# The feed forward's first turn is placed behind the rotated queries' turn in TensorE's order

**Profiler page.** One profiled execution on the slowest core, in us unless ns is written; L12 is line 12 of the kernel. 1 busy time (PEld: TensorE's weight loads), 2 busy tenths in 40 slices (PEclk: granted clock), 3 DMA queues, 4 the chain that ended last, 5 costly groups with the idle time before them and its releaser, 6 DMA issues. The chain is left out here.

```text
span 2195.8 us, 54297 instructions
## 1 busy us (share of the span) xinstructions
PE 2109.6 (96%) x21396; PEld 1306.9 (60%) x21396; DVE 1943.7 (89%) x2648; ACT 1763.6 (80%) x2142; POOL 1152.2 (52%) x507
## 2 busy tenths in 40 slices
PE   7999999995999999999999999999999999999996
PEld 3333333323666666666666666666676666666663
DVE  7899999535999999999999999999999999999984
ACT  2455656784889999899998899988999989998873
POOL 2100000005767666676676676666766667666650
PEclk8999999998999999999999999999999999999998
DMA  5011200000111111111111111111111111111111
GB/s 149 25 34 34 82 6 7 2 1 25 40 40 38 51 46 34 44 37 49 50 37 43 30 49 56 34 40 30 58 50 37 34 34 55 49 40 32 40 31 29
DMA packets 54961, 87.98 MB, mean 40 GB/s; under 512 B 16373, under 2 KB 37683, under 8 KB 54707
## 3 DMA queue, kind: packets, MB, share of 16 engines
q1 hardware_dynamic: 54707, 84.46, 13.8%
HBM read 29.51 MB, written 4.19 MB: 15 GB/s over the span
## 5 line engine op out<-in xcount | busy, mean ns | idle before, releaser
L1056 POOL TENSOR_TENSOR prod_s<-qk_n,tab 128x1024 f32<-128x1024 f32 x192 | 450.4, 2367 | 506.7 <-DVE qk_n L1212 506.7
L1506 PE MATMUL pj<-wqkv_sb,xs 128*128 128x512 f32 x1152 | 568.2, 616 | 9.8 <-ACT xs L1361 4.7
L1151 POOL TENSOR_TENSOR rnorm<-ssum,minus_half 128x32 f32<-128x32 f32 x96 | 521.2, 5430 | 9.2 <-issue 7.5
L705 ACT ACTIVATE probs<-st 128x1024 f32<-128x1024 f32 (+3 forms) x320 | 273.7, 894 | 170.4 <-PE st L792 89.7
L625 DVE TENSOR_REDUCE mpart<-sc 128x1 f32<-128x512 f32 (+3 forms) x560 | 337.4, 668 | 32.3 <-PE sc L770 16.1
L1506 PEld LDWEIGHTS pj<-wqkv_sb,xs 128*128 128x128 f32 x1152 | 196.9, 191 | 169.6 <-issue 156.5
L1219 DVE TENSOR_TENSOR prod_c<-qk_n,tab 128x1024 f32<-128x1024 f32 x192 | 234.6, 1222 | 4.0 <-POOL tab L1144 0.7
L1226 DVE TENSOR_TENSOR prod_c<-prod_c,prod_s 128x1024 f32<-128x1024 f32 x192 | 234.8, 1223 | 3.3
L1200 DVE TENSOR_REDUCE ssum<-squares 128x16 f32<-128x1024 f32 x192 | 224.7, 1211 | 4.0 <-ACT squares L1372 4.0
L1515 PEld LDWEIGHTS tb<-ident,prod_c 128*128 128x128 f32 x1536 | 176.1, 141 | 84.7 <-issue 84.5
L1372 ACT ACTIVATE squares<-pj 128x1024 f32<-128x1024 f32 x192 | 196.7, 1024 | 28.2 <-PE pj L1506 25.9
(11 more groups left out here) (159 smaller groups left out, 3782.2 us busy)
## 6 DMA issues: line engine op xcount, KB each, us to landing
v_odd<-v_even SPq DMA_DIRECT2D x96, 384.0 KB, 3.5
v_odd<-v_even SPq DMA_DIRECT2D x96, 128.0 KB, 3.4
wqkv_sb<-in_L_ffn_Wqkv_dram SPq DMA_DIRECT2D x18, 512.0 KB, 3.7
q_rows<-q_parts SPq DMA_DIRECT2D x48, 96.0 KB
k_rows<-k_parts SPq DMA_DIRECT2D x9, 384.0 KB
wo_sb<-in_L_ffn_Wo_dram SPq DMA_DIRECT2D x6, 512.0 KB, 4.1
rot<-const_rot_dram SPq DMA_DIRECT2D x1, 2048.0 KB, 11.5
w_sb<-in_L_ffn_W_dram SPq DMA_DIRECT2D x6, 341.0 KB
```

Source lines behind the costliest of these rows:

```text
L705: a.activation(probs[n % 2][:, 2 * r:2 * r + 2, off:BANK], st_bank[r][:, :, off:BANK], ACT.Exp, scale=float(DK) ** -0.5).then_inc(exp_done ...
L1056: eng.tensor_tensor(dst[:, :, ::-1, :], src, table.broadcast_to([P, HEADS, 2, DIM_HEAD // 2]), ALU.mult).then_inc(sin_done[p], 1)
L1151: g.tensor_tensor(rnorm[:].rearrange("p k h -> p (k h)"), ssum[:].rearrange("p k h -> p (k h)"), minus_half[:, 0:2 * HEADS], ALU.pow).then ...
L1506: last = pe.matmul(pj[:, r * BANK:(r + 1) * BANK], xs[s][:], wqkv_sb[:, cols], start=True, stop=True)
```

**Timings so far.**

| | us |
|---|---|
| median of 3 executions | 2200.06 |
| lowest, highest | 2200.03, 2204.5 |
| the profiled execution's own time | 2197.67 |
| its span | 2195.8 |
| TensorE busy (PE) | 2109.6 (96%) |
| VectorE busy (DVE) | 1943.7 (89%) |
| ScalarE busy (ACT) | 1763.6 (80%) |
| GpSimd busy (POOL) | 1152.2 (52%) |

**Task.**

```python
def attn_layer(x, Wqkv, qs, ksc, Wo):
    qkv = x @ Wqkv
    q, k, v = jnp.split(qkv, 3, -1)
    q, k, v = (sh(q), sh(k), sh(v))
    q = l2norm(q) * qs
    k = l2norm(k) * ksc
    q = q * cos * scale + rotate_half(q) * sin * scale
    k = k * cos * inv + rotate_half(k) * sin * inv
    out = local_attention(q, k, v)
    return out.transpose(0, 2, 1, 3).reshape(b, n, INNER) @ Wo

def ffn_layer(x, g, bln, W1, b1, W2, b2):
    mu = x.mean(-1, keepdims=True)
    var = ((x - mu) ** 2).mean(-1, keepdims=True)
    xn = (x - mu) / jnp.sqrt(var + 1e-05) * g + bln
    hg = xn @ W1 + b1
    a, gate = jnp.split(hg, 2, -1)
    return a * jax.nn.gelu(gate, approximate=False) @ W2 + b2

for i in range(DEPTH):
    x = attn_layer(shift_tokens(x), Wqkv[i], q_scale[i], k_scale[i], Wo[i]) + x
    x = ffn_layer(shift_tokens(x), ln_g[i], ln_b[i], W1[i], b1[i], W2[i], b2[i]) + x
```

**Modification.** In slot 0 of a chunk TensorE's order becomes queries' turn, then feed forward's turn; it was the other way round. The wait on `sc_taken` stays where it is, and the other engines' programs are the same.

```diff
                             if mlp and k < 3 and 3 in on:
                                 pe.wait_ge(sc_taken, done(n - 3))
-                            if mlp and k == 0:
-                                ffn_turn(f)
                             if mlp and k == 1:
                                 pe.wait_ge(ffn_loaded, 16 * FFN_LOADS * ffn_layers(l, c))
                                 feature(f, 0)
                             if 2 in on:
                                 turn_qk(n - 2, 0)
+                            if mlp and k == 0:
+                                ffn_turn(f)
```

**After the run.** The kernel needs nearly the same time, 0.22% more.

| | before | after |
|---|---|---|
| median of 20 executions each, us | 2198.85 | 2202.88 |
| lowest, highest | 2194.56, 2204.5 | 2198.12, 2209.7 |
| ratio to before, 95% interval | | 1.0022 [1.0014, 1.0031] |
| span of the profiled execution, us | 2195.8 | 2201.6 |
| TensorE, VectorE, ScalarE busy, us | 2109.6, 1943.7, 1763.6 | 2118.3, 1943.7, 1759.7 |

What follows compares the result with a forecast made beforehand. The prediction took TensorE to pace the loop, with room on VectorE. Late rows costing 24 x 0.5 to 0.55 us made about 12 us, put at 11 us for edge chunks: 2211 us, range 2200 to 2221 us.

Steps and rivals of the forecast that it cites:

- the forecast 11: Whole kernel: about 12 us summed, a little perhaps absorbed in edge chunks, so 11 us slower; slower by over 0.2% had 0.73.
- TensorE paces the loop: Steady layers, where the change acts: TensorE has few waits for other engines, the largest in the slot the change touches.
- VectorE's statistics start about 1.0 us later: Slot 0: behind the queries' turn of 1.04 us, statistics can start only near 1306.65 instead of 1305.64.
- The bias ends about 1.0 us later: Slot 0, VectorE working in order: the feed forward's bias ends near 1310.06 instead of 1309.06.
- ScalarE starts the feed forward's rows 0.55 us later: Slot 0: ScalarE, busy until 0.45 us after the bias at 1309.51, starts the rows some 0.55 us later.
- TensorE already waits for those rows: Slot 0, feed forward's turn back: TensorE follows the late rows by as much, 0.5 to 0.55 us, 24 times.
- The row read as the wait: Profile row of TensorE waiting for the rows the feed forward turns back, 7.9 us in 22 waits over the steady layers.
- The queries reach ScalarE earlier: Each slot the change touches: the 0.44 us wait for the taken queries shrinks, 22 x 0.44 = 9.7 us at most.
- the way to the other side: Rival: queries earlier, rows' delay swallowed by unseen slack; 9.7 us at most, 2190 us; faster by over 0.2% had 0.10.
- The rest of VectorE's delay, 0.45 us: VectorE: this part should vanish in its idle time before the hidden products, 33.6 us in 44 waits.
- 24 x 0.5 us = 12 us over the rows: All 24 swaps: TensorE's 0.5 to 0.55 us delay through bias and rows each time, about 12 us.

**Why the time rose by 4 us and not by the forecast 11.**

The prediction said slower, 2211 us in 2200 to 2221 us, because the feed forward's turn comes about 1.0 us later; the time was 2202.88 us. That it rose at all, and came out inside that range, is luck in part: nearly all of the rise came over another path than the one that was forecast. Step by step:

- *TensorE paces the loop, and VectorE's statistics start about 1.0 us later, near the end of both turns.* Right, a little too high: VectorE idles 0.79 us before them and starts them 0.87 us later, in every chunk.
- *The bias ends about 1.0 us later, and ScalarE starts the feed forward's rows 0.55 us later.* Right, a little too high: the bias starts 0.87 and ends 0.83 us later, the rows start 0.42 or 0.50 us later, and ScalarE now waits 0.71 us for the bias.
- *TensorE already waits for those rows, so it follows by as much, 0.5 to 0.55 us in each of 24 chunks.* This is the step that failed; it carried the whole sum. The turn back shifts by -0.06 to +0.02 us and the scores behind it by 0.00 or 0.08 us. The row read as the wait (7.9 us in 22 waits) was of the weight load (PEld), not of the matmul (PE), and it was hardly a wait: it is 21 times 0.24 us and once 2.9 us in an edge chunk, and 0.24 us is also what the loads of the projection ahead idle with nothing to wait for (lines below). In the same view the matmul waits for the rows once, 2.6 us. In the chunk at 1303 us before, rows ready at 1311.01 us stood 0.54 us ahead of their matmul, which starts 0.06 us behind them after the change. With VectorE's order altered so that the rows came 0.87 to 0.95 us late, every chunk lost 0.45 to 0.53 us; so the path is real, with 0.42 us of slack, and the change uses it up and costs 0.08 us where the rows are 0.50 us late. The Trainium skill, Perfetto Trace Analysis, section Tensor Engine Instruction, says that the end of a matmul in a profile is estimated, and that weight loads can be pulled ahead of matmuls in flight. By that rule an idle time of the load is not one of the matmul; the rows agree, with the load at 1311.12 us and its matmul at 1311.55 us.
- *The queries reach ScalarE earlier.* Right, and named as the way to the other side: the keys' turn is 0.32 to 0.40 us earlier. It is worth nothing, since TensorE then waits for the rows, which set the turn back at about the old time.
- *The rest of VectorE's delay, 0.45 us, vanishes in its idle time before the hidden products.* Wrong twice, and this is where the time went. The 0.45 us was slack of ScalarE in front of the rows; VectorE itself stays as late as it was, 0.83 us through slot 1's subtraction of the maxima. ScalarE's exponentials wait for that, and being in order pass it on to the copy of the projection, the gelu, the hidden product, and the second `feature` that waits for it. Before, the hidden product had 0.76 us and more of room on this chain in the first two chunks of the loop, but only 0.42 and 0.54 us in the third and fourth, where VectorE has idle times of 0.48 and 0.25 us of its own just before. Those two chunks lose 0.41 and 0.29 us there. So VectorE's idle time at the hidden product was not room of its own: the product's start hangs on ScalarE, which hangs on VectorE a slot earlier.

The lines behind the step that failed, before (start us, us, engine; the idle time just before an instruction and what ended it in brackets):

```profile
1309.76 1.96 PE L1506 MATMUL pj<-wqkv_sb,xs 128*128 128x512 f32 x4
...
1310.69 0.19 PEld L1506 LDWEIGHTS pj<-wqkv_sb,xs 128*128 128x128 f32 x1 [0.24 <-issue]
...
1311.12 0.14 PEld L1582 LDWEIGHTS sb<-ident,xr 128*128 128x128 f32 x1 [0.24 <-ACT xr L1433]
1311.55 0.60 PE L1582 MATMUL sb<-ident,xr 128*128 128x128 f32 x4
```

The matmul's own wait before, over 640 to 2160 us (us in total, times, longest):

```profile
PE sb L1582 <- ACT xr L1433: 2.6, 1, 2.6
```

The main cause of the 4 us is thus VectorE's lateness of 0.83 us, carried over ScalarE to the hidden product in two chunks of four; 3.6 us of the 4 are in the 19 undisturbed chunks, some 3.3 us of them by this way. Three things show it:

- With TensorE's order left as it was and VectorE made 0.78 us late by one longer operation (this kernel leaves out the 1e-5 added to the variances), the kernel took 1.0025 times as long, interval [1.0012, 1.0037], and its four chunk periods were 67.57, 67.56, 67.91 and 67.80 us against the changed kernel's 67.63, 67.56, 67.96 and 67.85 us and 67.55 us before.
- With the change in, and a product behind the bias made for 8 of 16 heads only (the others keep old values), so that VectorE was 0.29 us late, they were 67.63, 67.56, 67.63 and 67.56 us.
- In the third chunk of the loop VectorE's subtraction was 0.78, 0.83, 2.26, 2.69 and 2.74 us late in five kernels (one longer operation; the change; a multiply added in front of the statistics, of 0.48 and of 0.92 us; one of 0.91 us behind the bias), and the hidden product 0.36, 0.41, 1.84, 2.26 and 2.32 us: 0.42 us less each time. The three large ones come mostly from a clamp on VectorE that took 2.09 us in that chunk. In the last of them the bias was on time.

The 0.08 us of the first chunk is the path over the rows. In the third chunk the same 0.08 us is covered by the 0.41 us, and with the shortened product it is left there alone.

The sum shows the two mistakes. Forecast were 24 x 0.5 us = 12 us over the rows. Measured are (0.41 + 0.29) / 4 = 0.175 us a chunk over the exponentials, which were put at nothing, and 0.08 / 4 = 0.02 us a chunk over the rows, together 19 x 0.195 = 3.7 us against the 3.60 us of the trace. Of the 4.0 us between the medians, some 0.4 us are outside these chunks and not explained.

The kernel with the shortened product took 1.0017 times as long as before, interval [1.0007, 1.0028], though its loop lost only 0.77 us. Its executions had a mean granted clock of 0.9812 against 0.9831 before, and the loop of both profiled ones had 1.00, so the lower clock lay outside it. With time taken as a straight line over the clock, an estimate from 32 executions, it is 1.1 us slower than before (0.4 to 1.9 us). Why its executions had the lower clock is open.

**What to carry to other kernels.**

Before a wait of TensorE is priced, see whether it is the weight load or the matmul that waits; a load that waits while the work ahead still streams has slack, here 0.42 us. When an engine that runs in order becomes late, follow the lateness through every engine that takes its data, not only to its own next idle time: that idle time may end on a chain that starts at the same engine. And measure a loop by its period in each unrolled copy of the body, since the copies differ in slack, and in a loop like this one a delay meant as a probe should lengthen an instruction, not add one.

**What the runs showed of the hardware.**

One instruction added to VectorE per chunk, of 0.92, 0.91 or 0.48 us, cost 2.26, 2.32 and 1.82 us in one chunk of four and at most 0.14 us in the others. In that chunk a clamp of 32 columns, 0.181 us in the median, took 2.09 us, with a packet of the instruction queue 14 starting 0.66 to 0.83 us into it. A lateness of 0.78 us made without another instruction showed nothing of it, with no chunk over 67.91 us. A reorder that kept the number of instructions (the denominators' sum in front of the statistics) showed nothing of it either. That VectorE waited for its code is the likeliest reading, but it is not shown: it was not tried alone.

Over the executions of one kernel, 0.001 less mean granted clock went with about 1.3 us more, while the granted clock from 640 to 1900 us was 1.00 in all eight profiled executions.
